# A chain of eight transformer blocks on one core: own item orders for the ends of each layer stack, and four quantised steps on ScalarE

### Which function is being tuned?

```python
for i in range(NL):                       # NL = 6, a stack
    xn = _adaln(x, noise_emb, n1_w[i], n1_b[i])
    q, k, v = jnp.split(xn @ qkv_w[i].T, 3, axis=-1)
    q, k = _rope(q.reshape(B, L, H, HD)), _rope(k.reshape(B, L, H, HD))
    x = x + _attn(q, k, v, src_mask).reshape(B, L, D) @ so_w[i].T
    xn = _adaln(x, noise_emb, n2_w[i], n2_b[i])
    q = _rope((xn @ cq_w[i].T).reshape(B, L, H, HD))
    k = _rope((context @ ck_w[i].T).reshape(B, LC, H, HD))
    v = (context @ cv_w[i].T).reshape(B, LC, H, HD)
    x = x + _attn(q, k, v, ctx_mask).reshape(B, L, D) @ co_w[i].T
    xn = _adaln(x, noise_emb, n3_w[i], n3_b[i])
    x = x + (gelu(xn @ f1_w[i].T + f1_b[i]) @ f2_w[i].T + f2_b[i])

x = act_qdq(x)                            # block 5; act_qdq: scale by max|x|/32767, round, scale back
up, gate = act_qdq(x @ lpbq_dequant(w_up).T), act_qdq(x @ lpbq_dequant(w_gate).T)
sig = fixed_qdq_u16(sigmoid(gate))        # round(65536 * sig), at most 65535
gate = act_qdq(gate * sig)
o = act_qdq(gate * up)
return o @ lpbq_dequant(w_down).T
```

### What does the change do?

The ends of a stack ("pre", "first", "last", "post") get orders of their own, lists of DMAs that ScalarE issues of their own, and fills of their own; "middle" stays as it was. In "pre" the cross values ("vals", 2) stand right behind the two projections, ahead of the splitting of q, and ScalarE issues 12 of the 24 restacking DMAs instead of 4. "first" begins with the values of batch 0, three constant products, a centring step and nine more constant products, and then the scores, with none of the single constant products between the first scores. In block 5, ScalarE does the first rounding step of the sigmoid and of `up` (12 tiles), VectorE's order puts the scale of `up` inside the chain of products, and six constant products instead of three stand ahead of the gate products. The diff, the tables of places cut:

```diff
+PRE_PLACES = {
+    'load': {('n0',): 0},
+    'proj': {(0, 0): 1, (0, 1): 2},
+    'vals': {(2,): 3},
+    'hi': {(0, 0): 4, (0, 1): 9},
+    'st': {(0, 0, 0): 5, (0, 0, 1): 12, (0, 0, 2): 16, (0, 0, 3): 6, (0, 0, 4): 8, (0, 0, 5): 7, (0, 1, 0): 14,
+        (0, 1, 1): 13, (0, 1, 2): 10, (0, 1, 3): 11, (0, 1, 4): 17, (0, 1, 5): 15},
+}
...
+FIRST_PLACES = {
+    'vals': {(0,): 0, (1,): 114, (2,): 379},
+    'center': {(0, 0): 328, (0, 1): 172, (0, 2): 305, (1, 0): 1, (1, 1): 281},
+    'score': {(0, 0, 0, 0): 2, (0, 0, 0, 1): 3, (0, 0, 0, 2): 4, (0, 0, 0, 3): 5, (0, 0, 0, 4): 6, (0, 0, 0, 5):
...
+LAST_PLACES = {
+    'score': {(0, 0, 0, 0): 0, (0, 0, 0, 1): 1, (0, 0, 0, 2): 2, (0, 0, 0, 3): 3, (0, 0, 0, 4): 4, (0, 0, 0, 5):
...
+POST_PLACES = {
+    'center': {(1, 2): 0},
+    'var': {(1, 2): 1},
+    'load': {('cout',): 5, ('ffn',): 8, ('n2',): 2},
+    'apply': {(1, 2): 3},
+    'f1': {(1, 0): 4, (1, 1): 6},
+    'f2': {(1,): 7},
+}
+
...
@@ -160,8 +345,15 @@
     assert len(rest) == len(pre) - len(fused)
     first_norm = [(("center", b, 3), 1) for b in range(B)] + [(("gain", 0), 1)] + [(("var", b, 3), 1) for b in range(B)] \
         + [(("apply", 0, 0), 1)] + [(("apply", b, 3), 1) for b in range(B)]
-    return {"pre": first_norm + walk([rest]), "first": walk([own, pre]), "middle": walk([post, own, pre]),
-            "last": walk([post, own]), "post": walk([post])}
+    orders = {"pre": first_norm + walk([rest]), "first": walk([own, pre]), "middle": walk([post, own, pre]),
+              "last": walk([post, own]), "post": walk([post])}
+    for name, skipped, places in (("pre", len(first_norm), PRE_PLACES), ("first", 0, FIRST_PLACES), ("last", 0, LAST_PLACES),
+                                  ("post", 0, POST_PLACES)):
+        at = {(kind, *which): n for kind, all_of in places.items() for which, n in all_of.items()}
+        own = orders[name][skipped:]
+        assert {item for item, _ in own} == set(at) and sorted(at.values()) == list(range(len(own)))
+        orders[name][skipped:] = sorted(own, key=lambda x: at[x[0]])
+    return orders
 
 
 RING = {"s": 3, "e": 2}
@@ -196,8 +388,8 @@
 
 class Stretch:
 
-    def __init__(self, order, start, before=None):
-        self.order, self.start, self.before_it = order, start, before
+    def __init__(self, name, order, start, before=None):
+        self.name, self.order, self.start, self.before_it = name, order, start, before
         self.place, self.done, self.layer_of = {}, [], {}
         count = dict.fromkeys(COUNTED, 0)
         for n, (item, dl) in enumerate(order):
@@ -437,23 +629,35 @@
                     eng.dma_start((kst if u == 1 else qst)[b][rows, :, :], unit_parts(b, u)[r::2, part, :])\
                        .then_inc(stacked(b, u), 16)
 
-        ACT_STACKS = (("st", 0, 0, 0), ("st", 0, 1, 4), ("st", 1, 0, 0), ("st", 1, 0, 1), ("st", 1, 0, 4),
-                      ("st", 1, 1, 5), ("st", 1, 2, 0), ("st", 1, 2, 1))
-
-
-
-        FILL = {('center', 0, 2): 1, ('out', 0, 1): 1, ('out', 1, 1): 3, ('score', 0, 0, 0, 1): 1, ('score',
-                0, 0, 0, 2): 1, ('score', 0, 0, 0, 3): 1, ('score', 0, 0, 0, 4): 1, ('score', 0, 0, 0, 7): 1,
-                ('score', 0, 0, 1, 0): 1, ('score', 0, 0, 1, 4): 1, ('score', 1, 0, 0, 0): 1, ('score', 1, 0,
-                2, 1): 1, ('score', 1, 1, 0, 0): 2, ('var', 0, 2): 1}
+        ACT_STACKS = {"pre": (("st", 0, 0, 0), ("st", 0, 0, 1), ("st", 0, 0, 3), ("st", 0, 1, 0), ("st", 0, 1,
+                      1), ("st", 0, 1, 5)), "first": (("st", 0, 0, 0), ("st", 0, 1, 4), ("st", 0, 2, 0), ("st",
+                      1, 0, 3), ("st", 1, 0, 4), ("st", 1, 1, 0), ("st", 1, 1, 4), ("st", 1, 2, 1), ("st", 1, 2,
+                      3)), "middle": (("st", 0, 0, 0), ("st", 0, 1, 4), ("st", 1, 0, 0), ("st", 1, 0, 1), ("st",
+                      1, 0, 4), ("st", 1, 1, 5), ("st", 1, 2, 0), ("st", 1, 2, 1)), "last": (("st", 0, 2, 3),
+                      ("st", 1, 0, 2), ("st", 1, 0, 4), ("st", 1, 0, 5), ("st", 1, 1, 0), ("st", 1, 1, 5),
+                      ("st", 1, 2, 0), ("st", 1, 2, 1)), "post": ()}
+
+
+
+        FILL = {"pre": {}, "first": {("center", 1, 0): 3, ("score", 0, 0, 0, 0): 9, ("exp", 0, 0, 1, 0, 0): 1,
+                ("proj", 1, 2): 1, ("out", 0, 1): 1, ("var", 0, 2): 1, ("score", 1, 1, 0, 0): 2, ("proj", 0, 0):
+                1, ("out", 1, 1): 3}, "middle": {("center", 0, 2): 1, ("out", 0, 1): 1, ("out", 1, 1): 3,
+                ("score", 0, 0, 0, 1): 1, ("score", 0, 0, 0, 2): 1, ("score", 0, 0, 0, 3): 1, ("score", 0, 0, 0,
+                4): 1, ("score", 0, 0, 0, 7): 1, ("score", 0, 0, 1, 0): 1, ("score", 0, 0, 1, 4): 1, ("score",
+                1, 0, 0, 0): 1, ("score", 1, 0, 2, 1): 1, ("score", 1, 1, 0, 0): 2, ("var", 0, 2): 1}, "last":
+                {("score", 0, 0, 0, 1): 1, ("score", 0, 0, 0, 2): 1, ("score", 0, 0, 0, 3): 1, ("score", 0, 0,
+                0, 4): 1, ("score", 0, 0, 1, 0): 1, ("score", 0, 0, 1, 1): 1, ("score", 0, 0, 1, 4): 1,
+                ("score", 0, 0, 1, 6): 1, ("out", 0, 1): 2, ("var", 0, 2): 1, ("score", 1, 1, 0, 0): 2,
+                ("score", 1, 1, 2, 2): 1, ("exp", 1, 1, 1, 1, 0): 1, ("out", 1, 1): 3}, "post": {("center", 1,
+                2): 1, ("var", 1, 2): 1, ("f1", 1, 0): 2}}
 
         def stack_pe_items(pe, z, c):
             def fill(it, dst):
-                hold(pe, dst, FILL.get(it, 0))
+                hold(pe, dst, FILL[z.name].get(it, 0))
 
             def score(it):
                 _, b, a, g, n = it
-                if it in FILL:
+                if it in FILL[z.name]:
                     pe.wait_ge(s_free, z.room("s", it, 1))
                     fill(it, s_bank(z.use("s", it)[0]))
                 if g == 0 and n == 0:
@@ -524,7 +728,10 @@
 
             def pv(it):
                 _, b, a, g, kt = it
-                pe.wait_ge(e_free, z.after("e", ("exp", b, a, g, 1, kt), it))
+                ready = z.after("e", ("exp", b, a, g, 1, kt), it)
+                if g == 0 and kt == 0:
+                    ready = max(ready, z.after("e", ("vals", 2 if a else b), it))
+                pe.wait_ge(e_free, ready)
                 if g % 2 == 0 and kt == 0:
                     pe.wait_ge(v_free, z.ahead("evac", it))
                 slot = chunk_no(b, a, g, kt) % NPROB
...
@@ -749,7 +956,7 @@
 
             def stack(it):
                 _, b, u, slot = it
-                if it in ACT_STACKS:
+                if it in ACT_STACKS[z.name]:
                     act.wait_ge((part_hi, part_mid, part_lo)[part_in(u, slot)], z.after("hi", ("hi", b, u), it))
                     restack(act, b, u, slot)
 
...
@@ -1937,7 +2144,7 @@
         wr5 = carve(WT5 * P)
         wt5 = carve(WT5 * P).rearrange("p (t n) -> p t n", t=WT5)
         bmax5, bscale5, binv5 = (carve(NB5) for _ in range(3))
-        magic_off = carve(8)[:, 0:1]
+        magic_on, magic_off = (carve(8)[:, 0:1] for _ in range(2))
         xq5 = carve(T)
         gate5, up5, sig5, prod5 = (carve(TILES5 * S).rearrange("p (i n) -> p i n", i=TILES5) for _ in range(4))
         KINDS5 = ("x", "gate", "up", "prod", "out")
@@ -1953,16 +2160,16 @@
         def scales(k):
             return [("all", k)] + ([("whole", k)] if k == "out" else []) + [("scale", k), ("inv", k)]
 
+        PRODS5 = staggered("sig2", "prod", "max_prod")
         STEPS5 = [("max_x", 0), ("max_x", 1)] + scales("x") + [("x1", 0), ("x1", 1), ("x2", 0), ("x2", 1)] \
             + [("max_gate", i) for i in range(TILES5)] + scales("gate")[:1] + [("max_up", 0), ("max_up", 1)] \
             + scales("gate")[1:] + staggered("gate1", "gate2") + [("max_up", i) for i in range(2, TILES5)] \
-            + scales("up")[:1] + staggered("sig1", "sig2", "prod", "max_prod") + scales("prod")[:1] + scales("up")[1:] \
-            + [("up1", i) for i in range(TILES5)] + scales("prod")[1:] + [("whole", "prod")] \
+            + scales("up")[:1] + PRODS5[:6] + scales("up")[1:] + PRODS5[6:] + scales("prod") + [("whole", "prod")] \
             + staggered("prod1", "out", "max_out") + scales("out") + [("inv2", "out")] + staggered("out1", "out2")
         STEP5 = {name: n + 1 for n, name in enumerate(STEPS5)}
         assert len(STEP5) == len(STEPS5)
-        TIMES5 = {"loaded": 48, "w_dve": 7, "turned": 1, "w_ready": 3, "dve": len(STEPS5), "all_max": len(KINDS5),
-                  "up_whole": TILES5, "mm": 2 * TILES5, "evicted": 2 * TILES5, "sigmoid": TILES5, "out_mm": B}
+        TIMES5 = {"loaded": 48, "w_dve": 8, "turned": 1, "w_ready": 3, "dve": len(STEPS5), "all_max": len(KINDS5),
+                  "up_whole": 2 * TILES5, "mm": 2 * TILES5, "evicted": 2 * TILES5, "sigmoid": 2 * TILES5, "out_mm": B}
         s5 = dict(zip(TIMES5, events))
         at5 = dict(zip(TIMES5, spent3))
 
@@ -1990,6 +2197,7 @@
             blocks = lambda a: a.rearrange("p (k n) -> p k n", n=32)
             per_block = lambda a: a.unsqueeze(2).broadcast_to([P, NB5, 32])
             ve.wait_ge(s5["loaded"], at5["loaded"] + 48)
```

(99 more changed lines are left out.)

### Where does the old version spend its time?

How to read it: one execution, slowest core, us unless ns; L and a number is a source line. 1 busy time by engine, 2 the same in 40 slices (tenths; PEclk the granted TensorE clock), 3 DMA queues, 4 the chain that set the end, 5 groups by cost and what they waited for, 6 DMA issues and landing times.

```text
span 3210.2 us, 44948 instructions
## 1 busy us (share of the span) xinstructions
PE 2926.8 (91%) x15719; PEld 1035.3 (32%) x15719; DVE 2160.2 (67%) x3813; ACT 1889.8 (59%) x2677; POOL 823.8 (26%) x1327
## 2 busy tenths in 40 slices
PE   7898999979999999999999867999999999999988
PEld 3474444322322323222232222232322323232236
DVE  4316887649586785967668377768586776858634
ACT  5533444437667584775858533857667584766742
POOL 0003555532322222222213102223222222232211
PEclk9999999989999999999999978999999999999999
DMA  1101000001111111111101001011111111111130
GB/s 47 60 1 27 1 1 1 12 22 43 36 34 32 34 46 39 39 34 44 36 30 51 26 9 40 24 39 50 40 32 35 43 33 39 47 35 38 33 132 7
DMA packets 125506, 110.10 MB, mean 34 GB/s; under 512 B 49978, under 2 KB 116068, under 8 KB 125284
## 3 DMA queue, kind: packets, MB, share of 16 engines
q1 hardware_dynamic: 111460, 94.65, 9.8%
q10 hardware_dynamic: 13824, 12.59, 1.3%
HBM read 41.96 MB, written 0.52 MB: 13 GB/s over the span
## 4 chain that ended last, share of the span: by engine, by line
PE 65%; DVE 14%; ACT 7%; SPq 7%; issue 4%; DMA 2%; POOL 1%; ACTq 0%; DVEq 0%; POOLq 0%
PE ps L533 9%; SPq L437 6%; PE ps L471 6%; PE ps L360 5%; PE ps L504 4%; DVE arena L816 4%; PE ps L602 4%; PE ps L645 3%; ACT arena L686 3%; PE ps L661 3%; PE ps L1531 3%; PE ps L1519 3%; PE ps L479 2%; DMA arena<-arena 2%; PE ps L554 2%
## 5 line engine op out<-in xcount | busy, mean ns | idle before, releaser
L816 DVE TENSOR_REDUCE arena<-ps 128x1 f32<-128x512 f32 x1536 | 961.8, 683 | 100.2 <-PE ps L471 87.6
L686 ACT ACTIVATE arena<-ps 128x1024 f32<-128x1024 f32 x960 | 931.7, 1022 | 133.2 <-PE ps L504 127.4
L533 PE MATMUL ps<-arena 128*32 128x512 f32 x3840 | 507.4, 610 | 0.0
L471 PE MATMUL ps<-arena 49*128 49x512 bf16 x1536 | 373.0, 389 | 82.9 <-issue 36.6
L504 PE MATMUL ps<-arena 52*128 52x512 bf16 x1920 | 352.6, 387 | 27.6 <-ACT arena L686 21.0
L818 DVE TENSOR_REDUCE arena<-ps 128x3 f32<-128x462 f32 (+1 forms) x576 | 305.9, 580 | 88.5 <-PE ps L479 80.4
L913 POOL TENSOR_TENSOR arena<-arena,zeros 128x16 bf16<-128x16 f32 x192 | 42.6, 222 | 1184.3 <-DVE arena L816 792.1
L360 PE MATMUL ps<-consts 128*128 128x512 f32 x536 | 281.0, 630 | 24.3 <-DVE arena L2123 23.7
L471 PEld LDWEIGHTS ps<-arena 49*128 49x128 bf16 x1536 | 101.2, 93 | 483.5 <-DVE arena L816 366.7
L504 PEld LDWEIGHTS ps<-arena 52*128 52x128 bf16 x1920 | 90.9, 94 | 315.9 <-ACT arena L686 180.7
L1596 ACT ACTIVATE arena<-ps 128x1024 f32<-128x1024 f32 x96 | 98.1, 1022 | 156.3 <-DVE ps L1681 153.0
(11 more groups left out here) (385 smaller groups left out, 4265.3 us busy)
## 6 DMA issues: line engine op xcount, KB each, us to landing
arena<-arena SPq DMA_DIRECT2D x672, 64.0 KB
arena<-we_dram SPq DMA_DIRECT2D x24, 578.5 KB, 8.1
arena<-arena ACTq DMA_DIRECT2D x192, 64.0 KB
w<-weights_dram SPq DMA_DIRECT2D x26, 320.0 KB, 3.1
w<-weights_dram SPq DMA_DIRECT2D x13, 512.0 KB, 4.2
arena<-arena SPq DMA_DIRECT2D x384, 6.0 KB
arena<-arena SPq DMA_DIRECT2D x288, 19.2 KB
w<-weights_dram SPq DMA_DIRECT2D x39, 128.0 KB, 2.2
```

What stands on the lines that cost most here:

```text
L471: pe.matmul(s_bank(slot + r), qst[b][rows, idx, P * qt:P * (qt + 1)], kst[b][rows, idx, :], start=True, stop=True).then_inc(s_full, 1)
L533: mm = pe.matmul(bank(7)[32 * j:32 * j + 32, :], v, prob[:, slot, j, :], start=(g % 2 == 0 and kt == 0), stop=(a == 0 and g % 2 == 1 and k ...
L686: act.activation(prob[:, chunk_no(b, a, g, kt) % NPROB, 2 * p:2 * p + 2, :], e_bank(slot).rearrange("p (j n) -> p j n", j=2), ACT.Exp, sca ...
L816: op = ve.tensor_reduce(nmax[:, g % 2, r, n:n + 1], s_bank(slot + r), AX.X, ALU.max, negate=True)
```

### How long did it take before?

| | |
|---|---|
| time, median of 3 runs | 3218.59 us (3213.48 to 3224.15) |
| the profiled execution | 3212.27 us, span 3210.2 us |
| TensorE matmul busy | 2926.8 us (91%) |
| VectorE busy | 2160.2 us (67%) |
| ScalarE busy | 1889.8 us (59%) |
| GpSimd busy | 823.8 us (26%) |
| mean granted clock | 0.977 |
| granted clock 1855 to 1912 us / 1930 to 1950 us | 0.74 / 0.66 |
| first stack / block 5 / second stack | about 668 to 1854 / 1854 to 1916 / 1916 to 3100 us |

### Faster or slower?

New time over old: 0.9956, so close to no change.

| | before | changed |
|---|---|---|
| time, median (13 executions each) | 3218.59 us (3206.91 to 3225.53) | 3202.99 us (3190.57 to 3217.80) |
| ratio changed / before | | 0.9956 (95% interval 0.9940 to 0.9971) |
| the profiled execution's span | 3210.2 us | 3201.1 us |

The change makes the kernel 0.44% faster, by 14 us, with an interval of 9 to 19 us. Executions of one kernel spread by 19 to 27 us in this table, and the profiled execution of before lies 6 us under its median, so that the two traces differ by only 9 us. Single stretches of the traces say where time was won; the size of the whole comes from the medians.

A forecast was written before the change was run, and what follows sets the result against it. It took VectorE to bound block 5 and DMAs issued by SyncE to hold up a stack's first score. Block 5 -5, starts -2, ends -4 and perhaps -2: -13 us, 3205 us, range 3192 to 3216.

The forecast's parts named there:

- -5 in block 5: Block 5: twelve tiles leaving VectorE 4.4 us, an exposed all-reduce 0.6 us back, constant products some 1.3 us; together -5 us.
- -2 at the starts of the two stacks: Stack starts: 2 us back from the maxima, the first score 1 us later; net -1 us a stack, -2 us.
- -6 at their ends: Stack ends: fills ahead of first feed-forward products -4 us, the last layer's own order perhaps -2 us.
- The step that failed at the starts: Stack starts: 24 maxima, 1943.4 to 1961.2 us, against 15.5 us at 0.63 to 0.65 us each; 2 us come back.
- The term of the first score: Stack starts: sharing halves the DMA issue, but the last part comes some 4 us later; first score 1 us later.
- this step: Stack starts: nine constant products at 0.86 us fit into the first score's wait and leave the clock high.
- The strongest case against the change: Stack starts: twelve constant products at the lower clock delay the first score some 7 us; 3227 us; slower 0.06.
- The clock's part: Block 5: three more constant products should save some 1.3 us of gate products at the lower clock.
- What follows a stack's last layer: Stack ends: first feed-forward products take 6.22 us against 3.45; with fills ahead, 2 us a stack come back.
- The last layer's own order: Last layer of the stacks: its own order gives perhaps -2 us.

### Why was the prediction right in the whole and wrong in its parts?

The forecast was 3205 us, -13 us as -5 in block 5, -2 at the starts of the two stacks and -6 at their ends. The median came out at 3203 us. That the sum held is luck, since two errors cancelled: the starts give six times what was forecast (12 us by the traces, 14 us, 9 to 19, measured alone), and the ends take time instead of giving it.

**The main cause: the maxima of a stack's first scores run without a gap.** The kernel before with only the new beginnings took 3203.4 us against 3216.9 (ratio 0.9958, 0.9942 to 0.9973), as much as the whole change. A score product takes TensorE 0.4 to 0.6 us and its maximum VectorE 0.60 us, 1.20 us for the pair of maxima of one score item, so VectorE sets the pace as long as nothing else stands among the scores. Before, seven constant products, the values of batch 0 and the first products with the values stood there, and the first 17 pairs took 25.9 and 26.2 us from first to last; with the change they take 19.1 us in both stacks, 33 maxima without a gap. Over six stack starts with the old order, in three kernels, the stretch took from 24.6 us (mean granted clock 0.90) to 28.2 us (0.71); over eight with the new order and no single products, in four kernels, it took 19.1 us each time, at clocks of 0.50 to 0.59. The whole gain of the starts is in that stretch: the first layer's last output product comes 5.6 and 6.0 us earlier, and the four middle layers are as long as before within 1 us. Taking the seven constant products out of the old order brought the stretch to 23.9 and 23.4 us, and putting them into the new order to 23.7 and 23.6 us, so either step alone gives about a third of the gain, and the rest comes only when both are made: what stays between the scores holds VectorE up in the other's place. This rests on the traces. The medians are too coarse for it: with the seven taken out of the old kernel it was 8 us faster (3 to 13), and the changed kernel with the seven put in had the ratio 0.9959 (0.9938 to 0.9981) to before, no slower than without them, where its trace has it 9 us behind. Nor was the order of the items tried apart from the sharing of the DMAs that it came with.

**The step that failed at the starts** was the size of that term. The prediction counted 24 maxima at 0.63 to 0.65 us and expected 2 us back, less 1 us for a later first score. Back to back a maximum takes 0.60 us (44 in 26.39 us), so the first 24, which took 17.8 us, give back 3.4 us; and the gaps go on behind the 24th: those up to the 33rd bring another 3 us. The term of the first score was nearer. The last split part came some 4 us later, as forecast, since ScalarE evicts the values and issues four DMAs ahead of splitting k, and in these two traces the first score came 1.2 and 0.5 us later. Over eight starts with the new order and the twelve products it came at 26.1 to 28.7 us, over eight with the old one at 26.4 to 27.3 us: half a microsecond later on average where 1 us was forecast.

**The clock was not the reason.** The prediction wanted the constant products ahead of the first score (three, then nine) to leave TensorE's clock high, and this step failed. In the first stack of every trace with the new order and no single products the first scores ran at a granted clock of 0.50 (1.2 GHz) from 700 to 720 us, and VectorE was busy 10.00 of 10 us nonetheless. Without the twelve products the 17 pairs took the same 19.1 us, and the kernel 3196.5 us against 3216.9 (ratio 0.9928, 0.9906 to 0.9950). The strongest case against the change, that these products run at the lower clock and delay the first score by 7 us, did not come either: nine of them took 7.89 us and ended 1.7 and 1.9 us ahead of it.

**Block 5 came as forecast.** Twelve passes moved from VectorE to ScalarE's idle time, 4.4 us less, with 0.6 us back for an all-reduce that is no longer hidden: 3.8 us. The traces show 3.8 us in those steps. The clock's part was forecast at 1.3 us; the phase of the gate products took 10.17 us in all five traces with the change and 11.87 us in three of the four without it, 10.17 us in the other, 1.3 us on average. The kernel with block 5 alone changed measured 3208.6 us against 3216.9, 9 us faster (5 to 14), at whose lower edge these 5 us lie; where the rest would come from is not shown.

**The ends: right in the stack, wrong in the time.** What follows a stack's last layer was forecast 2 us shorter a stack and is 1.7 us shorter: 13.7 us each of eight times with the change, 15.4 us (once 16.2) ten times without. The last layer's own order was to give 2 us and shows nothing: 192.1 us on average with it, 192.3 without, in single layers from 189 to 197. But the kernel with only the new ends measured 3223.7 us against 3216.9 (ratio 1.0007, 0.9990 to 1.0023), and the whole change without them 3191.7 us against 3217.5 (ratio 0.9922, 0.9907 to 0.9936), where the whole change has 0.9956 (0.9940 to 0.9971). So in the changed kernel the new ends cost some 11 us (by the intervals 4 to 18), nearly half of what the beginnings and block 5 bring. It is not a cost that they have in any company: with the new ends but without the twelve constant products the ratio was 0.9928, as good as without the ends.

Where that goes is seen, but not proven. Block 7, the last one, which the change doesn't touch, took 122.1 us in two of the four traces with the new ends and 109.8 to 111.5 us in the other two and in all five without. In the two long ones TensorE's clock stood at its lower level for 27.3 us in one piece, in the midst of products that keep it busy; ahead of it TensorE had waited 0.42 to 1.00 us between a few products, and in the kernel before, whose block 7 is short, it waited 0.49 to 1.00 us at the same products. Together with 3.4 us some 10 us earlier that is 30.7 us, where six of the seven short ones have 6.8 us in the same part; the 23.9 us more at half the rate make 12 us, an estimate that fits the 12.2 us more that block 7 took. The changed kernel's 13 executions took from 3190.6 to 3217.8 us, and the six without the new ends 3188.9 to 3198.6 us, so the fastest executions of the changed kernel are as fast as those without its ends. The ends shift when block 7 starts, and the activity ahead of it. That this sets the low stretch was not tested by a shift alone, and four traces against five can be chance. The Trainium skill, in "TensorE: Matmul & The Clock Gate", Part 1, says that the monitor behind the clock runs on its own and that the same kernel meets it at another phase from run to run. The traces agree only so far: block 7, with the same code, took 110 or 122 us in traces of different kernels. None shows one kernel with both.

### What carries over to other kernels?

Where one engine's pace sets a stretch, look what stands between its pieces on the engine that feeds it, and clear all of it: here removing only the fills, or only the other work, left two thirds of the lost time. A constant product that is to hold the clock up is worth nothing where TensorE keeps pace at its lower clock, and does harm where it and the products behind it take longer than the follower's step (1.38 us at the full clock and 2.20 us at the lower one, against 1.20 us). Measure parts of a change both alone and left out: the ends looked like 2 us a stack in every trace of the stack and were a loss of some 11 us in the changed kernel.

### What did the runs show of the hardware?

- A stretch of 27.3 us at the lower clock can come amid products that keep TensorE busy. Block 7 took 12.2 us more in the two traces that have it there; among the first scores, where VectorE is the limit, it cost nothing (19.1 us for 17 pairs at 0.50 as at 0.59).
- The time of an execution goes with its mean granted clock. Of the 13 of the changed kernel the fastest had 3190.6 us at 0.981 and the slowest 3217.8 us at 0.972; changes of 3 us can't be timed against that spread, while stretches of a trace such as block 5's repeat to 0.02 us.
- The DMAs of 64 KB that ScalarE issues cost it 0.65 to 0.74 us each (four in 2.61 us, eight in 5.88 us), about as much as SyncE's (twelve in 9.02 us), and work behind them in ScalarE's list waits: its splitting of k began only 0.13 us after the four were issued.
